# A graph kernel's edge counting with the tile number of each range fixed in the program

## What was changed

Each range's number of tiles is a constant (`TILES`, 231 in sum); the first tile of a range is still computed, and now clipped so that the constant number of tiles fits. The loops are unrolled, and the waits on the ring are against constants. The ring runs through all tiles in one order (range after range) in place of four places for each of two ranges. One word of `table` holds a block's four starts, loaded once per block and engine. The cell numbers of a window have four buffers in place of two, all filled by ScalarE, the first four ahead of the counting. The 2-column matmuls that opened and closed each sum are gone, and the first and last tile carry the start and stop. In VectorE's turn, the loading of the next starts and `weigh` now stand before `reciprocals`. The 40 limits of the starts are written by GpSimd.

```diff
+TILES = (27, 13, 10, 9, 8, 7, 7, 7, 6, 6, 6, 6) + 8 * (5,) + 2 * (5, 4) + 15 * (4,) + (1,)
+HOTS_BEFORE = (0, *accumulate(TILES))
+AHEAD = 63
+CELL_SETS = 4
...
-        cell_w = sb("cell_w", [P, 2, ETP], F32)
+        cell_w = sb("cell_w", [P, CELL_SETS, ETP], F32)
...
-        def edge_tiles(eng, j, ahead):
-            word = eng.value_load(table[0:1, j:j + 1], min_val=0, max_val=65536 * (ETP + 1))
-            first, second, tiles = eng.snap(word & 255), eng.snap((word >> 8) & 255), eng.snap(word >> 16)
-            total = eng.alloc_register()
-            eng.reg_mov(total, ahead + 2 * tiles)
-            return (first, second, tiles, ahead), eng.snap(total, min_val=0, max_val=4 * NS * ETP)
+        def tile_ranges(eng, J):
+            word = eng.value_load(table[0:1, J:J + 1], min_val=0, max_val=(1 << 26) - 1)
+            first = eng.snap(word & 255)
+            starts = [first]
+            for shift in (8, 14, 20):
+                starts.append(eng.snap(first + ((word >> shift) & AHEAD)))
+            return (starts[0:2], starts[2:4])
+
+        def window_hots(j, starts):
+            for b, first in enumerate(starts):
+                before = HOTS_BEFORE[2 * j + b]
+                for lo in range(0, TILES[2 * j + b], 2):
+                    tiles = [nc.s_assert_within(first + u, 0, ETP - 1, skip_runtime_bounds_check_because=
+                                                "a start plus its tiles ends within ETP")
+                             for u in range(lo, min(lo + 2, TILES[2 * j + b]))]
+                    yield b, before + lo, tiles
...
             def evac(J, half):
-                act.wait_ge(K.window, 2 * J + half + 1)
+                act.wait_ge(K.slot, HOTS_BEFORE[2 * (2 * J + half + 1)])
...
             def turn(J):                                   # ScalarE
                 if there(J - 1):
                     evac(J - 1, 1)
-                    if there(J):
-                        window_cells(2 * J + 1, 1)
+                    if 2 * J + 3 < NW:
+                        window_cells(2 * J + 3)
...
                     evac(J, 0)
-                if there(J + 1):
-                    window_cells(2 * J + 2, 0)
+                if 2 * J + 4 < NW:
+                    window_cells(2 * J + 4)
...
             a.copy(hT[:], smallf[:, 0:NP]).then_inc(S0.h_sb, 1)
+            act.wait_ge(S0.fields, 1)
+            for j in range(CELL_SETS):
+                window_cells(j)
...
-            def one_hots(j, half, tiles_of):
-                first, second, tiles, ahead = tiles_of
+            def one_hots(j, starts):
                 dve.wait_ge(K.cellw, j + 1)
-                dve.sem_inc(K.taken, 1)
-                with dve.Fori(0, tiles, GROUP) as k:
-                    before = dve.snap(ahead + 2 * k)
-                    for b, begin in enumerate((first, second)):
-                        tile = sub_tile(begin, k)
-                        for u in range(0, GROUP, 2):
-                            dve.wait_ge(K.slot, before + b * GROUP + u + 2)
-                            for q in (u, u + 1):
-                                last = v.tensor_scalar(half_hot[:, b * GROUP + q], iota[:, b * HALF:(b + 1) * HALF],
-                                                       cell_w[:, half, bass.ds(tile + q, 1)],
-                                                       fields[:, 1, bass.ds(tile + q, 1)],
-                                                       ALU.is_equal, ALU.mult)
-                            last.then_inc(K.pair, 2)
+                for b, before, tiles in window_hots(j, starts):
+                    end = before + len(tiles)
+                    if end > RING:
+                        dve.wait_ge(K.slot, end - RING)
+                    for q, tile in enumerate(tiles):
+                        last = v.tensor_scalar(half_hot[:, (before + q) % RING], iota[:, b * HALF:(b + 1) * HALF],
+                                               cell_w[:, j % CELL_SETS, bass.ds(tile, 1)],
+                                               fields[:, 1, bass.ds(tile, 1)], ALU.is_equal, ALU.mult)
+                    last.then_inc(K.pair, len(tiles))
...
             def turn(J):                                   # VectorE
                 if there(J):
-                    one_hots(2 * J, 0, ranges[2 * J])
+                    one_hots(2 * J, ranges[J][0])
                 if there(J - 1):
                     read_digits(J - 1)
                 if there(J):
-                    one_hots(2 * J + 1, 1, ranges[2 * J + 1])
+                    one_hots(2 * J + 1, ranges[J][1])
+                if there(J + 1):
+                    ranges[J + 1] = tile_ranges(dve, J + 1)
+                if there(J - 1):
+                    weigh(J - 1)
                 if there(J - 3):
                     reciprocals(J - 3)
-                if there(J - 1):
-                    weigh(J - 1)
-                next_range(2 * J + 2)
-                next_range(2 * J + 3)
...
-            def window(j, half, tiles_of):                 # TensorE
+            def window(j, half, starts):
                 if later(j, 2):
                     pe.wait_ge(K.evac, j - 1)
-                for b in range(2):
-                    mm(big[:, 2 * half + b, 0:2], zero16[:, 0:P], zero16[:, 0:2], start=True, stop=False,
-                       skip_group_check=True)
-                first, second, tiles, ahead = tiles_of
-                with pe.Fori(0, tiles, GROUP) as k:
-                    before = pe.snap(ahead + 2 * k)
-                    for b, begin in enumerate((first, second)):
-                        tile = sub_tile(begin, k)
-                        for u in range(0, GROUP, 2):
-                            pe.wait_ge(K.pair, before + b * GROUP + u + 2)
-                            for q in (u, u + 1):
-                                last = mm(big[:, 2 * half + b, 0:HALF],
-                                          lane_hot[:, :, bass.ds(tile + q, 1)].rearrange("p l a -> p (l a)"),
-                                          half_hot[:, b * GROUP + q], start=False, stop=False, skip_group_check=True)
-                            last.then_inc(K.slot, 2)
-                for b in range(2):
-                    last = mm(big[:, 2 * half + b, 0:2], zero16[:, 0:P], zero16[:, 0:2], start=False, stop=True,
-                              skip_group_check=True)
-                last.then_inc(K.window, 1)
+                for b, before, tiles in window_hots(j, starts):
+                    end = before + len(tiles)
+                    pe.wait_ge(K.pair, end)
+                    for q, tile in enumerate(tiles):
+                        u = before + q - HOTS_BEFORE[2 * j + b]
+                        last = mm(big[:, 2 * half + b, 0:HALF],
+                                  lane_hot[:, :, bass.ds(tile, 1)].rearrange("p l a -> p (l a)"),
+                                  half_hot[:, (before + q) % RING], start=(u == 0),
+                                  stop=(u == TILES[2 * j + b] - 1), skip_group_check=True)
+                    last.then_inc(K.slot, len(tiles))
```

More of the change, by code:

```diff
@@ L11 @@
 from collections import namedtuple
+from itertools import accumulate, groupby
 import numpy as np
@@ L154, in build @@
         best80 = sb("best80", [2 * NS, 1], F32)
[L155 to L158, removed]
+        limits = sb("limits", [1, NS], F32)
+        begin = sb("begin", [1, 2, NT, 4], F32)
+        ahead = sb("ahead", [1, NT, 4], F32)
+        words = sb("words", [1, 2, NT], I32)
+        table = sb("table", [1, NT], I32)
         fields = sb("fields", [P, 3, ETP], F32)
-        cell_w = sb("cell_w", [P, 2, ETP], F32)
+        cell_w = sb("cell_w", [P, CELL_SETS, ETP], F32)
         cell_hot = sb("cell_hot", [P, 6, CELLS], BF16)
@@ L261, in build @@
         wT = sb("wT", [P, NWT, P], F32)
-        brow = sb("brow", [NB, P], F32)
+        brow = attn[0:NB, NT - 1]
         bcol = sb("bcol", [P, NB], F32)
@@ L274, in build @@
         L = sems("ld_", "attr src dst x w0 w1 w2 w3 w4 w5 w6 bias ab out")
-        C = sems("c_", "iota pads const ident ident16 free lane_no")
+        C = sems("c_", "limits iota pads const ident ident16 free lane_no")
         S0 = sems("s0_", "chain lane_rows lanes_T lanes16 rows ranks ranks_T best best_T table fields_T fields b_diag "
@@ L279, in build @@
         E1 = sems("e_", "sq link bound scale bias wide w_T w_sb spread rows_ps rows")
-        K = sems("k_", "cellw taken pair slot window evac digits countT absent counted excess rowmax logit "
+        K = sems("k_", "cellw pair slot evac digits countT absent counted excess rowmax logit "
                  "lmax shift exps probs probT probsb agg denom recip attn")
@@ L305, in later @@
             return not isinstance(n, int) or n >= k
-        def edge_tiles(eng, j, ahead):
-            word = eng.value_load(table[0:1, j:j + 1], min_val=0, max_val=65536 * (ETP + 1))
-            first, second, tiles = eng.snap(word & 255), eng.snap((word >> 8) & 255), eng.snap(word >> 16)
```

(56 more changed lines are left out.)

## The computation

```python
h = relu(layernorm(x))
Wh = h @ W.T + b_W                                   # layer 0
e = leaky_relu((Wh @ a_src)[src] + (Wh @ a_dst)[dst] + a_b[0], 0.2)
ex = exp(e - segment_max(e, dst)[dst])
attn = ex / segment_sum(ex, dst)[dst]
h_prime = segment_sum(attn[:, None] * Wh[src], dst) + h @ res_W.T + res_b
x = x + gru_cell(h_prime, h)

h = relu(layernorm(x))                               # layer 1
etypes = argmax(edge_attr_4, axis=1)
for _ in range(4):
    trans = einsum('nd,tod->tno', h, W_edge) + b_edge[:, None, :]
    a = segment_sum(trans[etypes, src], dst)
    h = gru_cell(a, h)
out = x + h
```

## The kernel as it stood

| | before |
|---|---|
| median of the runs | 458.15 us |
| the profiled execution, its own time | 458.77 us |
| its span in the trace | 456.9 us |
| TensorE matmul busy | 391.9 us (86%), 2544 instructions |
| VectorE busy | 265.6 us (58%), 746 instructions |
| ScalarE busy | 160.6 us (35%) |
| GpSimd busy | 98.9 us (22%) |
| counting matmuls (L1430) | 264, 342 ns each, 56.5 us busy in sum |
| counting one-hots (L930) | 264, 357 ns each, 75.1 us busy in sum |

### Its profile

The page is one execution under the profiler, slowest core; times in us unless marked ns, Lnnn a source line. Parts: engine busy times, 40 slices in busy tenths (PEclk is TensorE's granted clock), DMA queues, the critical chain, the costliest instruction groups (busy, mean ns, idle before and its releaser), DMA issues.

```text
span 456.9 us, 8180 instructions
## 1 busy us (share of the span) xinstructions
PE 391.9 (86%) x2544; PEld 280.3 (61%) x2544; DVE 265.6 (58%) x746; ACT 160.6 (35%) x339; POOL 98.9 (22%) x124
## 2 busy tenths in 40 slices
PE   1468856888888889978889999999999999999994
PEld 0365534657777779865337567475674656746693
DVE  6979886776666662576845544444454444544234
ACT  3522118434564654744322232222222222222022
POOL 2101000000000000001007760067700677005500
PEclk9969957888998999999999999999999999999999
DMA  6200000000000000001221331123321233202201
GB/s 154 49 1 1 0 1 0 1 2 1 2 1 2 2 1 1 1 1 47 93 98 47 102 93 71 47 64 99 98 76 47 61 100 100 75 31 74 65 3 32
DMA packets 14500, 19.93 MB, mean 44 GB/s; under 512 B 2591, under 2 KB 7728, under 8 KB 14460
## 3 DMA queue, kind: packets, MB, share of 16 engines
q1 hardware_dynamic: 10276, 12.90, 8.1%
q0 software_dynamic: 2912, 5.97, 5.2%
q10 hardware_dynamic: 1272, 0.54, 0.4%
HBM read 8.27 MB, written 11.13 MB: 42 GB/s over the span
## 4 chain that ended last, share of the span: by engine, by line
PE 72%; DVE 12%; issue 6%; ACT 5%; DVEq 4%; DMA 0%; POOL 0%; SPq 0%; ACTq 0%; POOLq 0%
PE small L1583 26%; PE big L1565 7%; PE small L1447 6%; PE big L1430 6%; PE small L1466 5%; DVE cell_hot L930 3%; PE small L1604 2%; PE small L1617 1%; PE big L1528 1%; DVEq L309 1%; PE small L1528 1%; PE big L1530 1%; PE big L1529 1%; PE small L1519 1%; PE small L1530 1%
## 5 line engine op out<-in xcount | busy, mean ns | idle before, releaser
L1583 PE MATMUL small<-nibbles,store 128*128 128x384 fp8e4 (+1 forms) x640 | 125.8, 353 | 1.4 <-DVE store L1107 0.8
L462 POOL DMA_INDIRECT scores<-messages,w_gat x91 | 88.2, 969 | 120.1 <-DMA messages<-store 93.5
L1583 PEld LDWEIGHTS small<-nibbles,store 128*128 128x128 f16 x640 | 62.3, 98 | 64.4 <-issue 7.3
L930 DVE TENSOR_SCALAR cell_hot<-iota,cell_w,fields 128x320 bf16<-128x320 f16 x264 | 75.1, 357 | 17.1 <-PE big L1430 7.7
L1430 PE MATMUL big<-cell_hot,store 128*128 128x320 bf16 x264 | 56.5, 342 | 20.1 <-DVE cell_hot L930 15.9
L1430 PEld LDWEIGHTS big<-cell_hot,store 128*128 x264 | 35.6, 145 | 36.5 <-issue 32.0
L693 ACT CAST store<-digit_words 128x512 f16<-128x512 f32 x40 | 24.6, 618 | 82.2 <-DVE digit_words L1103 82.2
L1103 DVE TENSOR_TENSOR digit_words<-big,edge_rows 128x512 f32<-128x512 f32 x40 | 27.4, 690 | 40.7 <-PE big L1565 40.7
L1565 PE MATMUL big<-wT,h 128*128 128x512 f32 x80 | 38.6, 599 | 3.0 <-ACT h L689 2.9
L448 POOL TENSOR_TENSOR rstd<-var_e,power 128x2 f32<-128x2 f32 x5 | 3.5, 695 | 140.7 <-DVE var_e L1091 140.7
L1046 DVE SCALAR_TENSOR_TENSOR cell_hot<-rz,cell_hot 128x256 f32<-128x256 f32 (+2 forms) x29 | 11.0, 380 | 38.0 <-ACT cell_hot L664 38.0
(11 more groups left out here) (269 smaller groups left out, 551.8 us busy)
## 6 DMA issues: line engine op xcount, KB each, us to landing
messages<-store SPq DMA_DIRECT2D x40, 256.0 KB, 2.0
scores<-messages,w_gat POOLq DMA_INDIRECT x91, 2.5
xn<-in_x SPq DMA_DIRECT2D x1, 576.0 KB
out<-xn SPq DMA_DIRECT2D x4, 128.0 KB
store<-in_edge_attr SPq DMA_DIRECT2D x1, 256.0 KB
wn<-in_L_gnn_W_edge SPq DMA_DIRECT2D x1, 256.0 KB, 6.4
wn<-in_L_gnn_Wi ACTq DMA_DIRECT2D x1, 192.0 KB, 3.9
wn<-in_L_gnn_Wh_g ACTq DMA_DIRECT2D x1, 192.0 KB, 6.1
```

What stands on the lines that cost most here:

```text
L462: g.indirect_dma_start(out=rows16[:, u].rearrange("p a f -> p (a f)"), out_offset=None, in_=table_rows[s % 2][:], in_offset=bass.IndirectO ...
L930: last = v.tensor_scalar(half_hot[:, b * GROUP + q], iota[:, b * HALF:(b + 1) * HALF], cell_w[:, half, bass.ds(tile + q, 1)], fields[:, 1, ...
L1583: last = mm(bank[:, 0:w], m16[s % 2][:, i, t, part], A8[:, t % 2, i, lo:lo + w, t // 2], start=(i == 0 and part == 0 and t == 0), stop=(i ...
```

## Measured

New time over old: 0.9598, so faster.

The changed kernel took 439.55 us (438.93 to 441.1) against 458.06 us of the kernel before timed beside it: a ratio of 0.9598, with a 95% interval of 0.9568 to 0.9629, or 18.5 us. That is inside the forecast range and 2.5 us under the forecast.

A forecast was written before the change was run, and what follows sets the result against it. It took the counting to be bound by waits alternating between TensorE and VectorE, neither full, with VectorE's turn deciding. Fewer tiles and a shorter turn gave 458 - 6 - 10 = 442 us, 432 to 451 in 8 of 10 cases.

The forecast's parts named there:

- The later steps keep their work and should only move forward.: Steps after the counting (about 35 to 171 us): their work stays the same and they only start earlier.
- A shorter turn, 1.2 us for each of eight blocks, about 10 us.: VectorE's turn after each aggregation: weighing and register loads ahead of the reciprocal mostly fall into waits, saving about 10 us.
- TensorE is nearly full: Steady counting blocks: TensorE limits the shorter turn's gain, busy 32.52 of 38 us, 5.5 us free in 3.5 blocks.
- 21 tiles less are worth about 6 us.: First counting windows: 56 tiles become 40 and 24 become 19, at VectorE's pace of 0.28 us each.
- The later windows change by a tile or two.: Counting windows after the first ones: tile numbers change only by one or two; no time was counted for them.
- A few tenths of a microsecond: TensorE in the counting: dropping the 2-column matmuls gives back a few tenths of a microsecond more.
- The four early cell buffers lie off the path.: Cell numbers of the counting windows: four buffers, filled early, were said not to affect the time.
- The way to the other side: Unrolled counting loops: register sums costing 0.15 us more per tile, 35 us over 231 tiles, giving about 462 us; slower 0.08.
- the one-hots go at the pace of VectorE's sequencer: VectorE in the counting: one-hots were said to follow one another at the sequencer's pace already before the change.

## Afterwards

### Why the prediction was right, and where its parts were wrong

The time was forecast as 442 us (432 to 451) and came out at 439.55 us, against 458.06 us before. The main cause of the gain is VectorE's turn, its sequence of work for one block, as forecast, and in it above all the register loads: in the kernel before, VectorE loaded the words of the next two windows between weighing (a block's attention weights times its counts) and the next one-hots, and TensorE waited for those. Moving these two loads alone, ahead of the reciprocal of an earlier block's sums, took the kernel before from 459.16 to 449.72 us, 9.4 us of the 18.5.

That the number came so near is partly luck. The sum was 6 us for fewer tiles and 10 us for the shorter turn. With the old tile numbers put back in the changed kernel it took 441.21 us, against 459.42 us of the kernel before timed beside it: fewer tiles were worth 1.7 us, which the ratios do not resolve, and all the rest 18.2 us. One term was too large and the other too small. In the profiled executions, taking a block's time from the start of its predecessor's count transposes to the start of its own (block 0's from the first counting matmul), blocks 0 to 2 are 14.7 us shorter than before, blocks 3 to 5 are 2.4 us longer, and blocks 6 to 8 are 6.8 us shorter.

Point by point:

- **"The later steps keep their work and should only move forward."** Right: from the start of the last aggregation to the end it is 265.0 us before and 265.4 us after.
- **"A shorter turn, 1.2 us for each of eight blocks, about 10 us."** Right in kind, and too small for each block. With the old tile numbers in the changed kernel, sixteen for each block from 3 to 8, a block took 8.9 us; before it was 10.5 to 10.9 us, and 12.1 and 12.4 us in two blocks with a spell at the lower clock. That is 1.6 to 2.0 us without the spells. The 1.2 us came from TensorE's free time, 38 us less 32.52 us busy; but one of the spells lay in that stretch (forty transposes in 4.03 us and not 2.41), so more was free. That TensorE is nearly full is right: it is busy 8.43 of 8.90 us in such a block. Weighing, forecast to end 0.5 us after the aggregation, ends 0.7 us after it, since it waits for ScalarE's counts. In the kernel as changed only blocks 6 to 8 have such a turn.
- **Two parts put together.** With the loads alone out of the way a block takes 9.6 us; weighing ahead of the reciprocal takes it to 8.9 us. With VectorE's old order (reciprocal, weighing, load) put back in the changed kernel it took 441.14 us, a difference that the ratios do not resolve. The loads need not move, if they are short: in the unrolled kernel with the old tile numbers and the old order, one load of one word stands behind weighing, and a block takes 9.6 us as well. Of the 9.4 us not all is the 0.9 us of each turn: the spells at the lower clock, below, are in it too.
- **"21 tiles less are worth about 6 us."** For the first windows right: 0.28 us a tile was forecast, and against the old tile numbers in the same kernel 22 tiles less up to the first block's transposes gave 6.14 us, 0.28 us each. Up to block 2 fewer tiles gave 9.7 us.
- **"The later windows change by a tile or two."** This is the step that failed. Behind the first four windows three lost 4, 4 and 6 tiles, and the five behind those gained one or two each. The constants leave 10 or 9 tiles for windows in which the kernel before needed 8, and the ring of one-hots between VectorE and TensorE holds 8. A ninth tile does not cost a ninth of the window: its one-hot has to wait until TensorE is done with an earlier block's aggregation, and with it weighing and the whole turn (VectorE stood idle for 3.30 us there in block 5). Blocks 3 to 5 got 9.2 us longer by their 8 tiles more, 1.3 us of it a spell at the lower clock, which all but used up the 9.7 us. With twelve places in the ring alone changed, these blocks fell from 13.2, 11.5 and 11.1 us to 9.4, 9.2 and 8.9 us, and the kernel took 428.97 us.
- **Tiles and order together.** With both put back it took 445.57 us; either one alone gives 4.4 us from there, and both give 6.0 us. The two gains do not add up, because the longer windows of blocks 3 to 5 keep the new order from working there (it loses 0.4 to 0.6 us in each of them).
- **"A few tenths of a microsecond" for the 2-column matmuls.** Right in kind: putting them back in the unrolled kernel with old tile numbers and old order cost 1 us by the medians (446.54 against 445.57 us, with overlapping intervals), and 0.5 us of that is a spell at the lower clock in the profiled execution.
- **"The four early cell buffers lie off the path."** Consistent with the run that moved only the loads: it keeps the two buffers and does the same 9.6 us a block as the unrolled kernel with the old tile numbers and order.
- **The way to the other side**, a register sum of 0.15 us for each unrolled tile, did not happen: one-hots follow one another every 0.275 us in the unrolled first window (56 of them in 15.40 us) and every 0.286 us in the loop (64 in 18.32 us). Its own terms, 442 us and half of 35 us, add up to about 460 and not 462 us. That the one-hots go at the pace of VectorE's sequencer is not shown: the lines named for it hold TensorE's matmuls, and they give the pace, not what sets it. Unrolling by itself neither costs nor gains in blocks 4 to 8, where the loop with its loads moved is as fast to 0.01 us.

Between the kernel before with only its loads moved (449.72 us) and the unrolled one with old tile numbers and old order (445.57 us) lie 4.2 us. The traces show 2.6 us in block 0, 0.5 us in block 1, 1.0 us in block 2 and 0.7 us in block 3; the last is a spell at the lower clock (forty transposes in 3.10 us and not 2.41). In block 0 three things changed at once: the first eight one-hots are made before TensorE begins (from 30.43 us in place of 34.01 us), VectorE no longer stands idle for 1.1 us behind the first block's one-hots, where the loads were, and one tile takes 0.01 us less. They were not tried one by one, so what these microseconds are due to stays open.

### What to carry to other kernels

Where an engine has to load registers for its next stretch, put the loads where it waits anyway, ahead of the wait and not behind it, or make them short enough to end beside other work; here two moved lines were worth half of a rewrite. When work per stage becomes a constant, compare the largest constant with the depth of the buffer between the engines: here one item over the depth moved everything behind it in the producer's program past the consumer's next stage. And compare stage by stage: two effects of one change, 9 us each, one up and one down, looked like almost nothing in the total.

### What was not expected of the hardware

The kernel before had two spells at TensorE's lower clock in blocks 4 and 7 of the counting, where TensorE had just been half idle. Busy us (instructions) of TensorE's matmuls and weight loads, VectorE, ScalarE and GpSimd by stretch, then the granted clock and the DMA share and GB/s:

```profile
106.00:108.00 2.00, 0.88 (x10) 0.78 (x8) 1.15 (x4) 1.79 (x3) 0.00 (x0) 1.00 0.00 0
108.00:110.00 2.00, 1.66 (x9) 1.08 (x10) 2.00 (x8) 0.39 (x2) 0.00 (x0) 1.00 0.00 0
110.00:112.00 2.00, 1.84 (x19) 1.75 (x19) 2.00 (x8) 0.93 (x2) 0.00 (x0) 0.53 0.03 8
112.00:114.00 2.00, 2.00 (x26) 2.00 (x24) 0.47 (x2) 0.00 (x0) 0.00 (x0) 0.62 0.00 0
```

A granted clock of 0.53 is mostly the 1.2 GHz level. Forty transposes took 3.91 us in this spell, 4.03 us in the other (at 144 us), and 2.41 us in the blocks between: 3.1 us in all. With the loads moved there was no such spell from block 4 on. In blocks 5, 6 and 8, which have no spell in either kernel, moving the loads gave 0.9, 1.3 and 1.1 us, in blocks 4 and 7 it gave 2.8 and 2.5 us. So the loads' own part is the larger one in these traces; how much of the 9.4 us in the medians the spells explain stays open, since the mean clocks of the executions do not order their times. Of the kernel before one execution at a mean of 0.979 took 457.47 us and those at 0.953 to 0.957 between 458.79 and 460.03 us; with the loads moved, executions at 0.963 and at 0.980 lie within 1 us of each other.

The loads were dearer than expected: in the kernel before, the two words and what is taken from them kept VectorE's sequencer for about 1.4 us (105.18 to 106.55 us, in a turn whose one-hots began at 107.21 us), nearly as long as weighing 1280 numbers on each partition (1.55 us), and the loop's head and the first addresses took it another 0.6 us. The page Advanced Engine Details and Errata of the Trainium skill gives, in Control Flow Timing, about 108 ns for a compare-and-branch. No run here measures a branch alone; the longest piece of the loop's head in that turn is 0.14 us, and the trace does not say what part of it is a branch.
